# Values and denominators of two attention layers in one product of nine columns a head

### What is the reference?

```
# first attention, per head
scores = q @ k.T / sqrt(8)
scores = where(allowed, scores, -1e9)
w = softmax(scores, axis=-1)      # exp(s - max) / sum(exp(s - max))
out = w @ v                       # then heads side by side, @ W_out

# local attention: the same with a mask of 32 keys back
```

### What was edited?

The values of a head get a ninth column of ones, so that one product gives both the weighted values and the denominator. Nine columns for two units fit in the 32 rows of a head group, so the four units of a sequence go into two banks (`att[0]`, `att[1]`), two units in each. At the end of each half ScalarE copies the bank to `sums`. Three steps after the last values of a sequence TensorE gathers the denominators with two products by 0/1 matrices (`dn0`, `dn1`), each repeated for the eight features of its head; ScalarE copies them out; VectorE inverts one quarter in each of the next four steps; then two more products (`num0`, `num1`) gather the values and VectorE multiplies. Unused masks are dropped from the constants, and `attention_phase`, which nothing called, is removed.

```diff
+            LAST_VALUES = 8 + LAG + 2 + 6
-            K_END = 8 * NU + 8 + LAG + 2
+            K_END = 8 * NU + 8 + LAG + 10
...
+                for name, lag in (("dn", 3), ("invert", 4), ("invert", 5), ("invert", 6), ("invert", 7), ("num", 8)):
+                    done = k - lag - LAST_VALUES - 8 * (HP - 1)
+                    if done >= 0 and done % (8 * HP) == 0 and done // (8 * HP) < NB:
+                        found.append(...)
...
-                s_ps, t_ps, att, den = bank[0:3], bank[3:6], bank[6], bank[7]
+                s_ps, t_ps, att = bank[0:3], bank[3:6], bank[6:8]
...
-                            if u % HP == 0 and j == 0:
+                            half = u % HP // 2
+                            if u % 2 == 0 and j == 0:
                                 if b > 0:
-                                    pe.wait_ge(o_done, b)
-                                for o_ps in (att, den):
-                                    pe.matmul(o_ps[:, :], zero[0:1, 0:P], zero[0:1, :], start=True, stop=False, skip_group_check=True)
+                                    pe.wait_ge(sums_out, 2 * b - 1 + half)
+                                pe.matmul(att[half][:, :], zero[0:1, 0:P], zero[0:1, :], start=True, stop=False, skip_group_check=True)
...
                             for h in range(HP):
-                                pe.matmul(att[rows(h), j * P:j * P + w], vx[u % 2][:, j, h, :], et[h][j % 2][:, 0:w], start=False, stop=last,
-                                          skip_group_check=True)
-                            for h in range(HP):
-                                mm = pe.matmul(den[rows(h), j * P:j * P + w], C("ones4")[:, u % HP * 32:(u % HP + 1) * 32], et[h][j % 2][:, 0:w],
-                                               start=False, stop=last, skip_group_check=True)
+                                mm = pe.matmul(att[half][rows(h), j * P:j * P + w], vx[u % 2][:, j, h, :], et[h][j % 2][:, 0:w], start=False,
+                                               stop=(u % 2 == 1 and j == NT - 1), skip_group_check=True)
                             mm.then_inc(av_step, 1)
+                        def gather(name, b):
+
+                            o_ps = (s_bank if name == "num" else t_bank)((name, b))
+                            pe.wait_ge(sums_out, 2 * b + 2)
+                            for half in range(2):
+                                mm = pe.matmul(o_ps[:, :], C(f"{name}{half}"), sums[half][:, :], start=(half == 0), stop=(half == 1))
+                            mm.then_inc(s_full if name == "num" else t_full, 1)
...
+                        def invert(b, t):
+                            dve.wait_ge(t_taken, T_AT["dn", b] + 1)
+                            at = slice(t * P, (t + 1) * P)
+                            dve.reciprocal(rden[:, at], dn[:, at]).then_inc(inverted, 1)
+
                         def divide(b):
-
-                            dve.wait_ge(av_step, NT * HP * (b + 1))
-                            dve.reciprocal(rden[:, :], den[:, :]).then_inc(den_ready, 1)
-                            dve.wait_ge(den_ready, b + 1)
-                            dve.tensor_tensor(oT[:, b * T:(b + 1) * T], att[:, :], rden[:, :], ALU.mult).then_inc(o_done, 1)
+                            src = full(("num", b))
+                            dve.wait_ge(inverted, NT * (b + 1))
+                            dve.tensor_tensor(oT[:, b * T:(b + 1) * T], src[:, :], rden[:, :], ALU.mult).then_inc(s_taken, 1)
...
+                        def keep(b, half):
+                            act.wait_ge(av_step, NT * (HP * b + 2 * half + 2))
...
+                            act.activation(sums[half][:, :], att[half][:, :], ACT.Copy).then_inc(sums_out, 1)
...
+                                elif name == "dn":
+                                    src = full(("dn", n))
+                                    if n > 0:
+                                        act.wait_ge(inverted, NT * n)
+                                    act.activation(dn[:, :], src[:, :], ACT.Copy).then_inc(t_taken, 1)
...
-                            pool.tensor_tensor(vx[u % 2][:, :, :, :].rearrange("p n h w -> p (n h) w"), v[b % 2][:, :, :, :].rearrange("p n h w -> p (n h) w"),
-                                               C("ones4")[:, r * 32:(r + 1) * 32].unsqueeze(1).to_broadcast([P, NT * HP, 32]),
-                                               ALU.mult).then_inc(v_ready, 1)
+                            at = (DH + 1) * (u % 2)
+                            ones = C("ones")[:, 0:HP * (DH + 1)].rearrange("p (h w) -> p h w", h=HP).unsqueeze(1).to_broadcast([P, NT, HP, DH + 1])
+                            pool.tensor_tensor(vx[u % 2][:, :, :, at:at + DH + 1], v[b % 2][:, :, :, r, :], ones, ALU.mult).then_inc(v_ready, 1)
```

More of the change, by code:

```diff
@@ L74 @@
           ("cos", P, T), ("sin", P, T), ("iota", P, E), ("ones", P, P), ("onehot8", P, 8),
-          ("hm4", P, 4), ("on4", P, 4), ("one4", P, 4), ("ones4", P, 4 * 32)]
+          ("hm4", P, 4), ("on4", P, 4), ("one4", P, 4), ("dn0", P, P), ("dn1", P, P), ("num0", P, P), ("num1", P, P)]
 C_AT, C_COLS = pack(CONSTS)
-MASKS = [("far", P), ("near", P), ("causal", P), ("band_prev", WINDOW), ("band", P), ("diag8", 8), ("reach", T), ("reached", T), ("window", P + WINDOW), ("windowed", P + WINDOW)] + [
+MASKS = [("diag8", 8), ("reach", T), ("reached", T), ("window", P + WINDOW), ("windowed", P + WINDOW)] + [
     (f"lat{t}", LAT) for t in QUARTERS]
@@ L85, in constants, with put @@
     c = np.zeros((P, C_COLS), np.float32)
-    def put(name, a):
+    def put(name, a, add=False):
         at, rows, cols = C_AT[name]
-        c[:rows, at:at + cols] = a
+        c[:rows, at:at + cols] = a + add * c[:rows, at:at + cols]
     r = np.arange(P)
@@ L107, in constants @@
     put("one4", r[:, None] % 32 == DH * ((np.arange(HP)[None, :] + 1) % HP))
-    put("ones4", np.broadcast_to(np.arange(4 * 32)[None, :] % 32 // DH == np.arange(4 * 32)[None, :] // 32, (P, 4 * 32)))
+    row, col = r[:, None], r[None, :]
+    for half in range(2):
+        for n in range(2):
+            own = (row // 32 == col // 32) & (col % 32 // DH == 2 * half + n)
+            at = row % 32 - (DH + 1) * n
+            put(f"num{half}", own & (at == col % DH), add=n > 0)
+            put(f"dn{half}", own & (at == DH), add=n > 0)
     put("onehot8", r[:, None] % 8 == np.arange(8)[None, :])
@@ L123, in constants @@
         allowed[f"lat{t}"] = np.arange(LAT)[None, :] <= (t * P + q) // CHUNK
-    for name, ok in allowed.items():
-        at, _, cols = M_AT[name]
-        m[:, at:at + cols] = np.where(np.broadcast_to(ok, (P, cols)), 0.0, MASKED)
+    for name, (at, _, cols) in M_AT.items():
+        m[:, at:at + cols] = np.where(np.broadcast_to(allowed[name], (P, cols)), 0.0, MASKED)
     return c, m
@@ L885, in extras @@
                 found = [("bias", u - 1)] if i == 0 and 0 < u <= NU else []
+                for name, lag in (("dn", 3), ("invert", 4), ("invert", 5), ("invert", 6), ("invert", 7), ("num", 8)):
+                    done = k - lag - LAST_VALUES - 8 * (HP - 1)
+                    if done >= 0 and done % (8 * HP) == 0 and done // (8 * HP) < NB:
+                        found.append((name, (done // (8 * HP), lag - 4) if name == "invert" else done // (8 * HP)))
                 b = u // HP + 1
@@ L893, in swapped_phase @@
             for k in range(K_END):
-                S_USES += [("s", k, n) for n in range(2) if s_step(k)] + [e for e in extras(k) if e[0] != "v"]
-                T_USES += [("t", k, n) for n in range(2) if t_step(k)] + [e for e in extras(k) if e[0] == "v"]
+                S_USES += [("s", k, n) for n in range(2) if s_step(k)] + [e for e in extras(k) if e[0] not in ("v", "dn", "invert")]
+                T_USES += [("t", k, n) for n in range(2) if t_step(k)] + [e for e in extras(k) if e[0] in ("v", "dn")]
             S_AT = {use: n for n, use in enumerate(S_USES)}
             T_AT = {use: n for n, use in enumerate(T_USES)}
-            (s_full, s_taken, t_full, t_taken, a_ready, b_ready, v_ready, av_step, qk_ready, den_ready,
-             o_done, cleared) = sems(tag, "s_full s_taken t_full t_taken a_ready b_ready v_ready av_step qk_ready "
-                                     "den_ready o_done cleared")
+            (s_full, s_taken, t_full, t_taken, a_ready, b_ready, v_ready, av_step, qk_ready, ones_set, inverted,
+             sums_out, cleared) = sems(tag, "s_full s_taken t_full t_taken a_ready b_ready v_ready av_step qk_ready "
+                                       "ones_set inverted sums_out cleared")
             with ExitStack() as c:
@@ L906, in swapped_phase @@
                 qT, kT, a, up, kx = pair("qT", T), pair("kT", T), pair("a", T), pair("up", T), pair("kx", T)
-                v, vx = pair("v", NT, HP, 32), pair("vx", NT, HP, 32)
+                v, vx = pair("v", NT, HP, HP, DH + 1), pair("vx", NT, HP, 32)
+                sums = pair("sums", T)
                 nmax = pair("nmax", NT, P)
```

(67 more changed lines are left out.)

393 lines of the change are left out of this document (removed).

### What does the profiler show before the change?

How to read it: one execution, slowest core, us unless ns; L and a number is a source line. 1 busy time by engine, 2 the same in 40 slices (tenths; PEclk the granted TensorE clock), 3 DMA queues, 4 the chain that set the end, 5 groups by cost and what they waited for, 6 DMA issues and landing times. The chain is left out here.

```text
span 5175.3 us, 69254 instructions
## 1 busy us (share of the span) xinstructions
PE 4276.4 (83%) x22344; PEld 2232.1 (43%) x22344; DVE 3453.9 (67%) x9721; ACT 2006.9 (39%) x4163; POOL 1702.4 (33%) x1574
## 2 busy tenths in 40 slices
PE   7999986689889776878887888875499988998699
PEld 2333332255546434656565665653233322333344
DVE  3444444444434348999999999994488877899311
ACT  1232332222222333444444444443256645665232
POOL 1122200023210003444444444440277747777000
PEclk8999986778875687777778777776699998999799
DMA  1000000000000000000000000000022112221000
GB/s 79 1 1 1 1 1 0 0 1 2 2 2 0 0 5 1 1 1 1 1 1 1 1 1 1 1 1 0 23 65 68 65 41 70 66 65 61 0 6 10
DMA packets 42624, 84.35 MB, mean 16 GB/s; under 512 B 4560, under 2 KB 8656, under 8 KB 41936
## 3 DMA queue, kind: packets, MB, share of 16 engines
q1 hardware_dynamic: 42032, 73.76, 4.5%
q10 hardware_dynamic: 288, 6.73, 0.3%
HBM read 77.85 MB, written 2.62 MB: 16 GB/s over the span
## 5 line engine op out<-in xcount | busy, mean ns | idle before, releaser
L1253 PE MATMUL bank<-a2kT,a2qx 128*128 128x32 f32 (+37 forms) x1024 | 518.1, 659 | 276.8 <-ACT a2ex L1403 273.0
L1380 DVE MATCH_REPLACE8 a2rest<-a2top,a2rest 128x40 f32<-128x40 f32 (+49 forms) x1440 | 600.0, 425 | 0.0
L1524 POOL TENSOR_TENSOR a2ex<-a2ex,a2rest 128x512 f32<-128x512 f32 (+5 forms) x264 | 321.9, 1246 | 814.2 <-ACT a2rest L1414 814.2
L1376 DVE MAX8 a2top<-a2rest 128x8 f32<-128x40 f32 (+49 forms) x1440 | 520.0, 424 | 0.0
L1046 DVE TENSOR_REDUCE a0nmax<-bank 128x1 f32<-128x256 f32 (+3 forms) x512 | 231.5, 487 | 351.5 <-PE bank L970 350.8
L1277 PE MATMUL bank<-a2v,a2et 128*128 128x129 f32 (+10 forms) x2560 | 423.6, 300 | 24.7 <-ACT a2et L1425 24.7
L1253 PEld LDWEIGHTS bank<-a2kT,a2qx 128*128 128x128 f32 x1024 | 248.1, 300 | 410.8 <-issue 334.0
L1425 ACT ACTIVATE a2et<-bank 128x512 f32<-128x512 f32 (+2 forms) x344 | 187.2, 567 | 538.5 <-PE bank L1270 538.4
L1112 ACT ACTIVATE a0et<-bank 128x256 f32<-128x256 f32 (+3 forms) x512 | 196.2, 434 | 498.4 <-PE bank L976 498.3
L1277 PEld LDWEIGHTS bank<-a2v,a2et 128*128 128x128 f32 (+10 forms) x2560 | 341.8, 195 | 101.9 <-ACT a2et L1425 47.2
L2212 POOL TENSOR_TENSOR mfbu<-mfdtu,mfbs 128x1024 f32<-128x1024 f32 x128 | 299.3, 2351 | 132.0 <-DVE mfhs L2248 107.7
(11 more groups left out here) (457 smaller groups left out, 8924.9 us busy)
## 6 DMA issues: line engine op xcount, KB each, us to landing
mfbs<-mfb_rows SPq DMA_DIRECT2D x128, 256.0 KB, 3.2
mbbs<-mbb_rows SPq DMA_DIRECT2D x128, 256.0 KB, 3.1
wts<-w_dram ACTq DMA_DIRECT2D x1, 5995.0 KB, 19.0
xT<-xT_dram SPq DMA_DIRECT2D x1, 2048.0 KB, 25.4
out_dram<-t8xn SPq DMA_DIRECT2D x8, 256.0 KB, 2.3
mask<-masks_dram SPq DMA_DIRECT2D x1, 1076.0 KB, 20.9
cst<-consts_dram SPq DMA_DIRECT2D x1, 794.0 KB, 18.8
f_wi<-ints_dram ACTq DMA_DIRECT2D x1, 576.0 KB, 3.7
```

The lines of the kernel that those rows point to most:

```text
L1253: pe.matmul(s_ps[k][:, at:at + w], qx[X % 2][:, n, :, :].rearrange("p h q -> p (h q)"), kT[X // NG % 2][:, 0:w], start=True, stop=False, s ...
L1376: dve.max(top[p][:, r, n, :], tile_of(rest[p], k, at, i)).then_inc(found, 1)
L1380: dve.match_replace(left, top[p][:, r, n, :], left, TAKEN).then_inc(replaced if r < ROUNDS - 1 else taken, 1)
L1524: pool.tensor_tensor(ex[X % 2][:, at], ex[X % 2][:, at], rest[X % 2][:, at], ALU.subtract).then_inc(kept, 1)
```

### How long did it take before?

| what | value |
|---|---|
| median of 3 runs | 5177.26 us (5172.71 to 5179.41) |
| profiled execution's own time | 5177.24 us |
| its span in the profile | 5175.3 us |
| TensorE busy | 4276.4 us (83%) |
| VectorE busy | 3453.9 us (67%) |
| ScalarE busy | 2006.9 us (39%) |
| GpSimd busy | 1702.4 us (33%) |
| mean granted TensorE clock | 0.834 |

### Faster or slower?

New time over old: 0.9737, so faster.

The changed kernel took 5038.3 us (median of 4 runs, 5032.99 to 5054.16) against 5177.99 us before: the ratio is 0.9737, with a 95% interval of 0.9714 to 0.976. The forecast was 5073 us with a range of 5025 to 5130 us.

The account below looks back on a forecast made before the run. TensorE was taken to bound both attention stretches. The terms 128 + 27 + 45 - 62 - 7 gave 131 us, less 27 us for exposed waits left 104 us: 5073 us, range 5025 to 5130 us.

Parts of the forecast that it names:

- TensorE bounds both stretches: Both attention stretches: TensorE, busy 639.68 of 683 us and 420.34 of 468 us, sets the time, running in program order.
- The removed products, 128 us: TensorE, both stretches: dropping the denominators' products, 98.6 and 64.1 us busy, counted at 80%, saves some 128 us.
- The wait for the reciprocal, 27 us: End of each sequence: seven waits a stretch total 42 us; quartered reciprocals leave a third, so 27 us come back.
- the clock won back, 45 us: After each wait TensorE runs at the lower clock; 45 us is won back, mostly in the second stretch.
- The gathering products, 62 us: Added on TensorE: four gathering products a sequence, priced at 1.98 us per two, cost about 62 us over sixteen sequences.
- The tail, 7 us: After a stretch's last values: copies and the last reciprocals cost 3.5 us a stretch, 7 us in all.
- The lost cover for the row maxima, 27 us taken off: The halved values step no longer covers all the latency of VectorE's maxima; exposed waits take 27 us off the gain.

### Why was the prediction right, and which of its terms were not?

**The cause.** The change made the kernel 139.7 us faster (5177.99 to 5038.3 us), and 133.8 us of the profiled span's 137.4 us lie in the two attention stretches that it touches. Three terms make that up; two were priced by a run each, and the third is the difference, if they add up. Putting back as many products as were removed, by issuing every product of the values twice, lengthened the two stretches by 90.5 us; issuing the new gathering products twice lengthened them by 53.3 us. So the products net to some 37 us, and the remaining 96.6 us (133.8 - 90.5 + 53.3) are the wait for the whole reciprocal and the low clock behind it, less what the longer tail costs. That is the main cause: more than twice what the products give net, though about as large as the removed products by themselves. The split moves a little with the clock. Over whole periods at a granted clock of 1.00 the doubled products cost 95 us for the eight sequences of both stretches, and by that price 92 us are left for wait and clock.

The wait and the low clock are shown directly in part. With the four quarters put back into one reciprocal of 512 columns the changed kernel's stretches took 47.7 us longer; with a block as long as the old one (4.0 us on VectorE) put at the step where the kernel before had it, they took 71.2 us longer. The rest of the 96.6 us, 25 us, is by subtraction (35 us if the 9.2 us that the longer tail costs are counted back in). What differs there can be seen: behind the same gap the local low clock lasted about 7 us in the changed kernel with that block and about 16 us in the kernel before. By an estimate from these lengths, seven times half of 9 us, that is 32 us. A second subtraction, without gathering products on either side, gives more: the kernel before without its denominators' products needed 1095.5 us for the two stretches, the changed one without the cost of its gathering products would need 992.5 us, 103 us less. But the former spent 44 us more at the low clock than the kernel before with these products, which is worth at most half of that, so by an estimate this way gives 81 to 103 us.

**TensorE bounds both stretches.** Right. In whole local periods of the changed kernel it is busy for 181.36 of 192.05 us, and doubling the values' or the gathering products lengthened the stretches by 90.5 and by 53.3 us.

**The removed products, 128 us.** Right in kind, too large. The step that failed in size was to count 80% of their busy time (98.6 + 64.1 = 162.7 us). The products put back cost 90.5 us, 56% of it, or 95 us by the periods at a clock of 1.00. Removed alone from the kernel before they gave 84.1 us, or at most 106 us if the longer low clock of that run is added back at half its length. Blocks of short products overlap by far more than a look at two neighbours suggests: in the timeline of the kernel before the eight records of one local block (four products) start at 1269.18 us and span 0.48 us, and 0.30 us after that start the next block begins, at 1269.48 us.

**The wait for the reciprocal, 27 us, and the clock won back, 45 us.** The forecast was that most of a wait of 2.62 or 3.40 us a sequence would go, and with it the lower clock behind it. The mechanism was right, the size too small: 72 us forecast, 96.6 us by difference even after the longer tail. The trace before had the numbers: a gap of 3.40 us, then some 16 us at a granted clock of 0.50, in each of seven local periods, at most 3.4 + 8 = 11.4 us a period or 80 us, and in the first stretch 2.62 us and about 4 us at the low clock, some 32 us. Together that is 112 us, and 96.6 us plus the 9.2 us of the longer tail are 106 us. I had read the mean clocks of the stretches and not cut up the stretch behind a gap. Nor did the quarters keep a third of the wait, as forecast: they took 0.94 us each and not 0.84, but a whole local period of the changed kernel, read out, has no gap above 0.24 us.

The Trainium skill's page "TensorE: Matmul & The Clock Gate", section "HAM oscillation — how this bites in real kernels", describes this pattern: a matmul kernel that waits again and again falls back to the lower clock after each wait, and pays more than the wait. The traces here agree in the main: behind every local gap of 2.49 to 3.41 us the granted clock fell to 0.50, and in whole periods without such gaps it is 1.00. Yet a gap did not always bring it: with a block put back at the old step, the clock stayed at 1.00 behind two of the seven gaps of 2.83 us in the first stretch. And in the changed kernel it fell for 17 us near the end of the local stretch, with no gap above 0.24 us in the 12 us before.

**The gathering products, 62 us.** Priced at 1.98 us a pair from the projections in the timeline. Nearly right: 53.3 us, 1.67 us a pair; 1.98 us was the span of a pair with its overlap and not its cost.

**The tail, 7 us,** for what now follows the last values of a stretch. Nearly right: from the last product of queries by keys to the last multiplication it is 25.9 us (first stretch) and 25.0 us (local) where it was 24.1 and 17.6 us, 9.2 us more in all.

**The lost cover for the row maxima, 27 us taken off.** The forecast was that a values step of half the length would expose waits for VectorE's maxima. Wrong. Over four local periods TensorE was idle for 9.7 us ahead of its mask products in the changed kernel, and for exactly as long with the values step doubled. Over four periods of the first stretch it was 15.3 us in both. So the shorter step exposed no wait, and this term of the forecast's sum was nothing.

The errors offset in part, so that the time fell inside the range is partly luck. Against the forecast of 104 us the products gave 37.5 us less; wait and clock, net of the tail, gave 31.6 us more (96.6 against 65), the gathers cost 8.7 us less, and 27 us had been taken off for nothing. That makes the 133.8 us of the stretches, 30 us over the forecast.

**What stays open.** How long the low clock lasts is not explained by the gap. In the local stretch a gap of 3.28 us four steps later in the sequence was followed by 3.4 to 7 us of it, one of 3.41 us at the old place by 7 to 9 us with gathering products behind it and by 14 us or more without them, and one of 2.62 us there by 10 to 17 us. In the first stretch gaps of 1.83 to 2.83 us were followed by anything from none to 10 us, with different lengths behind equal gaps of one kernel. Dense products of the whole array stood behind the gap where the low clock was short, but the clock also returned after 10 us with none just before, so this is a correlation and no shown rule. Each of these kernels has one profiled execution, so how much the lengths vary from one execution to the next was not seen either.

### What carries over to other kernels?

When TensorE is the bound, look for its recurring gaps first and read the granted clock in short stretches behind each: here a 3.4 us wait cost up to 11 us, and moving one multiplication of 0.69 us out of the blocked piece made the stretches 33 us shorter at no cost. A run that takes work out or doubles it can also change how long the clock is low (252 us against 208 us with the denominators' products taken out), so compare whole periods at the same clock too. Price small products by what the next instruction's start moves when they are taken away or doubled, not by the busy time of their group. A long VectorE instruction on a path that feeds TensorE belongs in pieces between the short ones, even if its total grows (four quarters at a median of 0.94 us against one reciprocal of 3.35 us).

### What did the runs show of the hardware?

- Four products of 32 array columns each, side by side, cost little more than one product of the full width. In the timeline of the changed kernel the four with 512 columns of data start at 165.75 us and the next instruction at 166.75 us, 1.00 us later; a full-width product with 512 columns costs 0.83 us (1.67 us a pair when doubled) to 0.91 us (1.82 us from a pair's start to the next instruction). One after the other they would take over 3 us, by an estimate from the same 0.83 us. The Trainium skill's page "TensorEngine Tiling (Array Packing)", section "Key Properties", says that different tiles can execute in parallel; the trace agrees.

```profile
165.75 1.07 PE L550 MATMUL bank<-a0et,a0vx 128*32 128x512 f32 x8
166.75 0.39 PE L509 MATMUL bank<-mask,identb 128*128 128x256 bf16 x2
```

- Gaps of 3.3 to 3.4 us in the local stretch were followed by a low clock of 3.4 to 19 us, depending on where in the order of work they fell and on what followed, and once by one that lasted for the 64 us to the end of the stretch.
- Behind gaps of 1.83, 1.96 and 2.83 us the clock fell in most cases and stayed at 1.00 in five of 28: two of seven with the kernel before's multiplication moved one step later, two of seven with a block of 4.0 us put back at the old step of the changed kernel, one of seven with its four reciprocals as one, none of seven in the kernel before without the denominators' products.
- Stages whose code is the same in all these kernels took 3976.8 to 4016.9 us. A difference of 20 us between two such programs need not come from what was changed; the stretches themselves have to be compared.
